# Edge stage of a graph layer: the tile loop written out, 32 gathers placed among the clears, one VectorE wait filled

**Profile.** The page is one execution under the profiler, slowest core; times in us unless marked ns, Lnnn a source line. Parts: engine busy times, 40 slices in busy tenths (PEclk is TensorE's granted clock), DMA queues, the critical chain, the costliest instruction groups (busy, mean ns, idle before and its releaser), DMA issues.

```text
span 2353.8 us, 39575 instructions
## 1 busy us (share of the span) xinstructions
PE 2118.7 (90%) x9840; PEld 1600.4 (68%) x9840; DVE 2148.2 (91%) x7506; ACT 1546.1 (66%) x3065; POOL 1758.2 (75%) x1203
## 2 busy tenths in 40 slices
PE   3766655999999999999999999997999998999997
PEld 3555534777777777777777777775777776777775
DVE  6999985899999999999999999995999998999998
ACT  4777753666666666666666666665777765777764
POOL 3211124788888888888888888886899999999998
PEclk8655567999999999999999999998999999999999
DMA  9999999777777777777777777777898987999885
GB/s 387 416 419 420 418 403 339 128 123 124 123 124 124 124 124 123 124 123 124 123 125 123 125 123 125 123 126 136 269 293 298 302 289 253 297 304 294 294 294 181
DMA packets 141175, 517.19 MB, mean 220 GB/s; under 512 B 20248, under 2 KB 20764, under 8 KB 109968
## 3 DMA queue, kind: packets, MB, share of 16 engines
q0 software_dynamic: 90096, 257.63, 52.3%
q1 hardware_dynamic: 50976, 258.38, 31.9%
HBM read 258.94 MB, written 256.98 MB: 219 GB/s over the span
## 4 chain that ended last, share of the span: by engine, by line
DMA 50%; POOL 39%; issue 9%; DVE 2%; POOLq 1%; PE 0%; ACT 0%; SPq 0%
DMA pre_gates<-pres,rows_u 35%; DMA pre_gates<-pres 15%; POOL pres L487 9%; POOL hs L531 6%; POOL hs L536 5%; POOL g L541 5%; POOL pre_gates L501 4%; POOL M L531 3%; POOL M L536 3%; POOL merge L541 2%; POOL more_results L541 2%; DVE psum L992 1%; POOLq L500 0%; DMA pres<-in_L_gnn_b_x2i 0%; DMA pres<-pre_gates 0%
## 5 line engine op out<-in xcount | busy, mean ns | idle before, releaser
L501 POOL DMA_INDIRECT pre_gates<-pres,rows_u x392 | 618.1, 1577 | 150.1 <-issue 120.1
L487 POOL DMA_INDIRECT pres<-in_x,gather_cols x392 | 387.8, 989 | 119.6 <-DMA pre_gates<-pres,rows_u 98.7
L1115 PE MATMUL psum<-Wh_hi,gT_hi 128*128 128x512 f32 (+1 forms) x782 | 327.9, 419 | 11.7 <-DVE gT_lo L983 7.5
L1115 PE MATMUL psum<-M_hi,gT_hi 128*128 128x512 f32 x784 | 327.5, 418 | 0.1
L1116 PE MATMUL psum<-Wh_lo,gT_hi 128*128 128x512 f32 (+1 forms) x782 | 312.3, 399 | 0.0
L1117 PE MATMUL psum<-Wh_hi,gT_lo 128*128 128x512 f32 (+1 forms) x782 | 312.1, 399 | 0.0
L1117 PE MATMUL psum<-M_hi,gT_lo 128*128 128x512 f32 x784 | 312.0, 398 | 0.0
L1116 PE MATMUL psum<-M_lo,gT_hi 128*128 128x512 f32 x784 | 310.8, 396 | 0.0
L624 ACT COPY pres<-psum 128x512 f32<-128x512 f32 x196 | 115.0, 587 | 286.8 <-DVE in_lo L858 286.8
L1077 PE MATMUL psum<-ident,hs 128*128 128x128 f32 (+1 forms) x782 | 185.8, 417 | 121.1 <-ACT hs L560 120.9
L466 POOL DMA_DIRECT2D pre_gates<-pres x93 | 50.9, 547 | 286.7 <-DMA pre_gates<-pres 286.6
(11 more groups left out here) (178 smaller groups left out, 5589.1 us busy)
## 6 DMA issues: line engine op xcount, KB each, us to landing
pre_gates<-pres POOLq DMA_DIRECT2D x98, 1024.0 KB, 11.7
pres<-pre_gates SPq DMA_DIRECT2D x97, 1024.0 KB, 6.4
xs<-in_x SPq DMA_DIRECT2D x50, 512.0 KB, 8.4
out<-g SPq DMA_DIRECT2D x49, 512.0 KB, 7.1
xs<-in_x SPq DMA_DIRECT2D x24, 1024.0 KB, 9.3
pres<-in_x SPq DMA_DIRECT2D x24, 1024.0 KB, 9.1
Wx<-in_x SPq DMA_DIRECT2D x24, 512.0 KB, 9.8
out<-merge SPq DMA_DIRECT2D x24, 512.0 KB, 8.0
```

The source lines that it names most:

```text
L487: nc.gpsimd.indirect_dma_start(out=xg[d][t % SLOTS], out_offset=None, in_=x, in_offset=bass.IndirectOffsetOnAxis(ap=gather_cols[:, t, d:d ...
L501: nc.gpsimd.indirect_dma_start(out=pre, out_offset=bass.IndirectOffsetOnAxis(ap=rows_u[:, t % SLOTS, d:d + 1], axis=0), in_=pre_new[d][t % ...
L1115: mm(to, left_hi, right_hi, start=first, stop=False)
```

**Old kernel.**

| | us |
|---|---|
| time, median of 3 (lowest, highest) | 2353.39 (2350.1, 2353.7) |
| the profiled execution, its span | 2355.46, 2353.8 |
| TensorE, VectorE, ScalarE, GpSimd busy | 2118.7, 2148.2, 1546.1, 1758.2 |
| first stage and start of the edges (0 to about 390) | DMA share 0.98 to 1.02 up to 380, 388 to 422 GB/s |
| edge tiles (scatters from 389.7 to 1635.7) | TensorE 99%, VectorE 91%, GpSimd 81%, ScalarE 65% busy and 124 GB/s between 600 and 1000 |
| last stage (from about 1640) | VectorE 97%, GpSimd 97% between 1700 and 2000 |

**Task.**

```python
h = jnp.maximum(_layernorm(x, axis=-1), 0.0)          # x: 50000 x 256
# gnn: batch norm of h over the nodes, then one step of messages
h = (feat - mean) * rsqrt(var + EPS) * gamma + beta
feat_in  = h @ W_in + b_in
feat_out = h @ W_out + b_out
a_in  = segment_sum(feat_in[src]  * iw[:, None], dst, num_segments=N)   # 25000 edges
a_out = segment_sum(feat_out[dst] * ow[:, None], src, num_segments=N)
xi = concatenate((a_in, a_out), axis=1) @ W_x2i + b_x2i
hh = h @ W_h2h
i_i, i_n = split(xi, 2, axis=1); h_i, h_n = split(hh, 2, axis=1)
g = sigmoid(i_i + h_i); new = tanh(i_n + h_n)
out = x + new + g * (h - new)
```

**Patch.** It concerns the edge stage and what borders on it.

- The hardware loop over tiles is gone; all 196 tiles are written out, on each engine.
- For the IN direction of 32 tiles (3, 9, 15, ..., 189) the gather goes into rows of `xs` and `hs`, the node slots of the first stage, which is over then; the two are now one tensor. 16 of these gathers stand among clears 25 to 28 of 32 (three clears each), 8 among the last two, 8 behind the last clear, ahead of the first scatter. The gathers of tiles 4 to 6 stand together behind clear group 28, where one pair had stood behind each group of clears.
- The last stage's first loads of x into `xs` (4 of the 8) wait until edge tile 141 has been read; the others stay.
- VectorE aggregates the variance right behind the statistics and does `split_s` and `move_rows` before it takes the reciprocal of ScalarE's square root.

```diff
--- before.py
+++ after.py
@@ -147,8 +147,8 @@
         A_rows = sb("A_rows", [P, ROWS, D])
         C_rows = sb("C_rows", [P, ROWS, D])
 
-        xs = sb("xs", [P, SLOTS, ROWS, D])
-        hs = sb("hs", [P, SLOTS, ROWS, D])
+        node_rows = sb("node_rows", [P, 2 * SLOTS, ROWS, D])
+        xs, hs = node_rows[:, 0:SLOTS], node_rows[:, SLOTS:2 * SLOTS]
 
         spare = [xs[:, k // 2].rearrange("p r f -> p (r f)")[:, (k % 2) * H2:(k % 2 + 1) * H2] for k in range(2 * SLOTS)]
         scaled, spare4 = spare[0:6], spare[6][0:4, :]
@@ -213,6 +213,11 @@
             return [flat_tile[:, k:k + ROWS * D].rearrange("p (r f) -> p r f", r=ROWS) for k in range(0, flat_tile.shape[1], ROWS * D)]
 
         results = groups_in(g) + groups_in(merge) + [more_results[:]]
+        xs_rows, hs_rows = ([half[:, b, j, :] for b in range(SLOTS) for j in range(ROWS)] for half in (xs, hs))
+        AHEAD_PART = 2 * ROWS
+        ahead_rows = hs_rows[0:AHEAD_PART] + xs_rows + hs_rows[AHEAD_PART:]
+        AHEAD_TILES = [3 + 6 * n for n in range(len(ahead_rows))]
+        assert AHEAD_TILES[-1] < TILES and len(hs_rows) == len(xs_rows) == 2 * AHEAD_PART
         x3 = groups_in(xs) + groups_in(Wx) + groups_in(Wh) + groups_in(edge_rows)
         h3 = groups_in(hs) + groups_in(M)
         assert len(results) == SLOTS and len(x3) == 2 * SLOTS and len(h3) == 6
@@ -259,6 +264,7 @@
             "scaled_ready weight_hi_ready weight_lo_ready halved_ready vec_saved spare_used")
 
         gathered = [sem(f"gathered_{b}") for b in range(SLOTS)]
+        ahead_in = [sem(f"ahead_in_{part}") for part in range(4)]
         cols_ready, idxT_ready = sems("cols_ready idxT_ready")
         estats_ready, evar_ready, estd_ready, erstd_ready, eln_ready, g_ready = sems(
             "estats_ready evar_ready estd_ready erstd_ready eln_ready g_ready")
@@ -301,13 +307,16 @@
 
         def over_tiles(engine, step):
 
-            for t in range(2 * SLOTS):
+            for t in range(TILES):
                 step(t, t // SLOTS, t % SLOTS)
-            with engine.Fori(2, TILES // SLOTS - 2) as i:
-                for b in range(SLOTS):
-                    step(i * SLOTS + b, i, b)
-            for t in range(TILES - 2 * SLOTS, TILES):
-                step(t, t // SLOTS, t % SLOTS)
+
+        def in_rows(t):
+
+            return ahead_rows[AHEAD_TILES.index(t)] if t in AHEAD_TILES else xg[IN][t % SLOTS]
+
+        def gathers_until(t):
+
+            return sum(1 if u in AHEAD_TILES else 2 for u in range(t % SLOTS, t + 1, SLOTS))
 
         def is_tile(t):
             return not isinstance(t, int) or 0 <= t < TILES
@@ -432,7 +441,10 @@
                     store3(g3.shifted(-2))
                     if g3.shifted(6).there:
                         load3("x", g3.shifted(6))
-            for group in range(len(x3)):
+            for group in range(SLOTS, len(x3)):
+                load3("x", Group(0, group))
+            sp.wait_ge(g_ready, AHEAD_TILES[3 * AHEAD_PART - 1] + 1)
+            for group in range(SLOTS):
                 load3("x", Group(0, group))
             for d in range(2):
                 sp.wait_ge(scattered[d], 16 * TILES)
@@ -483,6 +495,8 @@
             GATHERS_AHEAD = SLOTS + 3
 
             def gather(t, d):
+                if d == IN and t in AHEAD_TILES:
+                    return
                 before(pool, g_ready, t, SLOTS)
                 nc.gpsimd.indirect_dma_start(
                     out=xg[d][t % SLOTS], out_offset=None, in_=x,
@@ -507,14 +521,33 @@
             for t in range(SLOTS):
                 for d in range(2):
                     gather(t, d)
-            clears(8, 28)
+            clears(8, 25)
+
+            def gather_ahead(n):
+                nc.gpsimd.indirect_dma_start(
+                    out=ahead_rows[n], out_offset=None, in_=x,
+                    in_offset=bass.IndirectOffsetOnAxis(ap=gather_cols[:, AHEAD_TILES[n], IN:IN + 1], axis=0)).then_inc(
+                        ahead_in[n // AHEAD_PART], 16)
+
+            pool.wait_ge(hT_ready, GROUPS)
+            for i, first in enumerate((0, 4, 24, 28)):
+                for n in range(first, first + 4):
+                    gather_ahead(n)
+                clears(25 + i, 26 + i)
             for t in range(SLOTS, GATHERS_AHEAD):
                 for d in range(2):
                     gather(t, d)
-                clears(24 + t, 25 + t)
-            clears(31, CLEARS // CLEARS_AHEAD)
+            clears(29, 30)
+            pool.wait_ge(spare_used, 1)
+            for i, first in enumerate((8, 12)):
+                for n in range(first, first + 4):
+                    gather_ahead(n)
+                clears(30 + i, 31 + i)
+            assert CLEARS // CLEARS_AHEAD == 32
             for k, (r, n) in enumerate(REST_CLEARS):
                 pool.dma_start(pre_by_p[:, r * H2:(r + n) * H2], blank[:, 0:n * H2]).then_inc(rest_cleared, 16)
+            for n in range(16, 24):
+                gather_ahead(n)
             for t in range(TILES):
                 for d in range(2):
                     scatter(t, d)
@@ -641,7 +674,8 @@
                 if d == IN:
                     act.wait_ge(eln_ready, t + 1)
                     before(act, gT_ready, t, SLOTS)
-                ins = nc.scalar.activation(g[:, b, d, :], xg[d][b], ACT.Relu, bias=e_b[:, b, d:d + 1], scale=e_r[:, b, d:d + 1])
+                rows = xg[OUT][b] if d == OUT else in_rows(t)
+                ins = nc.scalar.activation(g[:, b, d, :], rows, ACT.Relu, bias=e_b[:, b, d:d + 1], scale=e_r[:, b, d:d + 1])
                 if d == OUT:
                     ins.then_inc(g_ready, 1)
 
@@ -870,10 +904,12 @@
                 v.scalar_tensor_tensor(s4[0:4, b].rearrange("p d r -> p (d r)"), s_hi[:, b % 2].bitcast(F32), row_masks[0:4, 1:2],
                                        s_ps, ALU.mult, ALU.add).then_inc(s4_ready, 1)
 
-            def spread_of(t, turn, b):
-                dve.wait_ge(gathered[b], turn * 32 + 32)
+            def spread_of(t, b):
+                dve.wait_ge(gathered[b], gathers_until(t) * 16)
+                if t in AHEAD_TILES[::AHEAD_PART]:
+                    dve.wait_ge(ahead_in[AHEAD_TILES.index(t) // AHEAD_PART], AHEAD_PART * 16)
                 for d in range(2):
-                    ins = v.bn_stats(e_stats[:, b, d, :], xg[d][b])
+                    ins = v.bn_stats(e_stats[:, b, d, :], xg[OUT][b] if d == OUT else in_rows(t))
                 ins.then_inc(estats_ready, 1)
 
             def variance(t, b):
@@ -942,17 +978,17 @@
                     merges(t + 3, (b + 3) % SLOTS)
                 if is_tile(t + 5):
                     stage(t + 5, (b + 5) % SLOTS)
-                if is_tile(t + 2):
-                    split_s(t + 2, (b + 2) % SLOTS)
                 if is_tile(t):
                     name_dummies(t, b)
                     split_in(t, b)
                 if is_tile(t + 4):
-                    spread_of(t + 4, turn + 1, b)
+                    spread_of(t + 4, b)
+                    variance(t + 4, b)
+                if is_tile(t + 2):
+                    split_s(t + 2, (b + 2) % SLOTS)
                 if is_tile(t):
                     move_rows(t, b)
                 if is_tile(t + 4):
-                    variance(t + 4, b)
                     e_factor(t + 4, b)
                 if is_tile(t):
                     name_rows(t, b)
```

**Estimate beforehand.** GpSimd's issuing was taken to set the pace of the edge tiles, 6.34 us each. The terms -40 + 7 - 2 + 1 = -34 us, with 2 us allowed for waiting scatters, gave -32 us: 2321 us, between 2310 and 2335.

**After the run.** Run time stayed within half a per cent, up by 0.16%.

| | before | changed |
|---|---|---|
| time, median (lowest, highest), 20 runs each | 2352.74 (2348.84, 2355.97) us | 2356.39 (2353.95, 2359.88) us |
| ratio to before, 95% interval | | 1.0016, 1.0010 to 1.0023 |
| span of the profiled execution | 2353.8 | 2353.7 |
| first scatter starts | 389.66 | 402.31 |
| from the first scatter's start to the last's | 1244.46 | 1235.42 |

The changed kernel is slower by 0.16%. 32 us of gain had been forecast. By the two traces the first scatter comes 12.65 us later and the edge tiles give back 9.04: +3.6 us, as much as the medians differ by (3.65). Part of this agreement is luck: these are single traces, and in the four other ones of kernels without early gathers the first scatter started anywhere from 387.61 to 390.54 us.

A forecast was written before the change was run, and what follows sets the result against it.

The forecast's parts named there:

- The step that failed: Edge tiles: with one gather fewer in six tiles GpSimd needs 6.13 us per tile, over TensorE's 6.05; nearly all reaches the end.
- scatters that wait for the one before where no gather lies between: Edge tiles lacking a gather: an allowance of 2 us, turning the sum of -34 us into -32 us.
- 23 x 128 KB at full bandwidth: Before the first scatter: 24 gathers ahead of the last clears, 0.3 us each at about 410 GB/s; 23 more cost 7 us.
- the last eight gathers cost nothing: Behind the last clear: 10.3 us of issue fit into the 11.5 us in which GpSimd waits for the clears.
- Later loads of x: Middle of the edge stage: four of the last stage's eight loads come there, an estimated 1 us lost.
- The estimate of 2 us back at the start: First scatters: only four of eight loads for the last stage now contend with them, an estimated 2 us back.
- The rival of the forecast: Edge tiles: written-out code fetched late beside the scatters loses 0.25 us over 180 tiles, 45 us: 2366 us; slower had 0.04.
- priced the written-out loop at nothing: Edge tile loop: unrolling costs nothing, as GpSimd's steps are as long in the unrolled tiles at either end.
- The price of nothing for VectorE's order: Edge tiles: other work in the square root wait takes VectorE from 6.19 to about 5.85 us; no term in the sum.
- 31 gathers fewer, the wait between scatters included: Edge stage: 31 gathers of 1.29 us leave GpSimd's stream, 40.0 us gained, with 2 us allowed for waiting scatters.

**Why the prediction was wrong.**

The forecast was 2321 us, a gain of 32 us. The kernel took 2356.39 us instead of 2352.74, 3.65 us more.

**The main cause: a missing gather frees only half of its time, since two scatters of one direction can't follow closely.** The step that failed says: with one gather fewer in six tiles GpSimd needs 6.34 - 1.29/6 = 6.13 us per tile, and nearly all of that reaches the end. It adds up only the times in which GpSimd issues. Each scatter also waits until the one before it in its direction has landed, that is, until its data is in the table and its semaphore says so. The chain of waits in the changed kernel has the figures (start, duration, what; POOLq is GpSimd's sequencer):

```profile
418.76 4.85 DMA pre_gates<-pres,rows_u
423.62 0.02 issue
423.64 0.04 POOLq L514
423.68 0.71 issue
424.39 1.44 POOL pre_gates L515
```

It is 4.85 us from the scatter's start to its landing and some 0.8 us more to the start of the next, 5.6 to 5.7 us in all. In a full tile, with two gathers between, GpSimd's own issuing takes 6.35 us and the wait is hidden behind it. In a short tile, with one gather left out, the issuing would take 5.07 us and the wait stands open. The 31 short tiles took 5.71 us in the mean, so each saves some 0.63 us instead of 1.29: 20 us instead of 40.

The proof is a kernel in which the two scatters behind each missing gather add into another table and do not wait. Its short tiles took 5.05 us, which is a saving of 1.30 us each, the 40 us of the forecast. It took 2333.65 us: its ratio to the kernel before is 0.9932 and the changed kernel's 1.0016, so it is 0.84%, some 20 us, faster than the changed one. The Trainium skill, in "DMA: Bandwidth & Descriptors", section "Rules for kernel authors", says that an accumulating DMA may lose another's write to the same bytes and that one has to wait for the earlier one's semaphore; by that rule the wait can't just be dropped while both go into one table. This kernel shows what the wait costs here, not what dropping it would do to the sums.

The forecast did allow 2 us for "scatters that wait for the one before where no gather lies between". This named the mechanism and missed its size by a factor of ten. The trace of before had the figure, in its last tiles, which have no gathers at all:

```profile
1608.77 1.54 POOL L501 DMA_INDIRECT pre_gates<-pres,rows_u  x1 [2.20 <-DMA pre_gates<-pres,rows_u]
1611.10 1.55 POOL L501 DMA_INDIRECT pre_gates<-pres,rows_u  x1 [0.80 <-DMA pre_gates<-pres,rows_u]
1614.37 1.55 POOL L501 DMA_INDIRECT pre_gates<-pres,rows_u  x1 [1.72 <-DMA pre_gates<-pres,rows_u]
```

It is 5.60 us from one scatter to the next of its direction, with GpSimd idle in between (5.43 to 5.60 in four such tiles). While both go into one table and wait for each other, that is about the floor of a tile, however many gathers are taken out.

**The start came 12.65 us later, not 7.** The mechanism was right: without its 32 early gathers the changed kernel had its first scatter at 390.5 instead of 402.3 us and took 2341.17 us, a ratio of 0.9964 to the kernel before, 0.52% or some 12 us less than the changed one. The size was priced as 23 x 128 KB at full bandwidth. But between 320 and 380 us the DMA engines moved 387 instead of 407 GB/s, 1.2 MB less. 3.0 MB more to move at 387 GB/s is 7.8 us, and 1.2 MB not moved is 3 more. The remaining 2 us or so are not placed. Part may be the six gathers of tiles 4 to 6, which now stand together: in the kernel without early gathers no clear was issued for over 7 us while they were, and the DMA share fell to 0.66. And single traces of kernels without early gathers differ by up to 2.9 us in this start (387.6 to 390.5). The loss of throughput has two parts. While the engines are busy they move less: the three kernels with the 24 gathers come to some 385 GB/s per full share, those without to some 405. And at times they run dry, it seems because GpSimd issues gathers and clears in one stream with three clears in flight: in two other kernels with these gathers, one gather of 4.06 and 5.00 us was followed by 4 us at a DMA share of 0.70 and 0.66. Smaller pieces are a likely reason for the first part, but no run tried that.

That the last eight gathers cost nothing was right: without them the first scatter stayed at 402.5 us and the ratio to the kernel before at 1.0018 (1.0008 to 1.0027).

**Later loads of x cost 5.4 us, not 1.** Beside four loads of 512 KB, started together, a scatter landed after 10.98 us instead of 4.85; that tile takes 11.76 instead of 6.38 us. The estimate of 2 us back at the start, for four loads fewer there, came out about right: the first three tiles took 22.1 us instead of 24.8. The third of them is a short tile and owes 0.7 us to its missing gather, which leaves 2.0. That these come from the loads was not tried alone.

**A full tile takes 6.38 instead of 6.35 us**: 0.03 us in some 150 tiles, near 5 us that the forecast didn't have. The time stands in GpSimd's own instructions, a gather of 1.01 instead of 0.99 us; without the early gathers it is split, 1.00 us for a gather and 1.58 instead of 1.57 for a scatter, and the tile is as long. Neither the written-out loop, nor VectorE's order, nor both together do it (6.35 us in all three), and not the early gathers themselves, without which it stayed 6.38. What of the rest does it (the joined tensor, the four semaphores, the steps that differ from tile to tile) was not tried and stays open.

The rival of the forecast, that code of the written-out loop comes late and costs 45 us, did not occur. The forecast priced the written-out loop at nothing, and alone it gave a ratio of 1.0011 (1.0001 to 1.0020), 0.2 to 4.7 us. The price of nothing for VectorE's order was right (1.0007, 0.9997 to 1.0016): GpSimd's issuing sets the pace of a full tile, and VectorE then waited for gathers instead.

Term by term, in us, the measured ones from one trace of each kernel:

| | forecast | measured |
|---|---|---|
| 31 gathers fewer, the wait between scatters included | -40 + 2 | -19.7 |
| later first scatter | +7 | +12.65 |
| four loads fewer at the start | -2 | -2.0 |
| the tile beside the four later loads | +1 | +5.4 |
| the other 155 tiles (full tiles 4.7, uneven ones 1.8) | 0 | +6.5 |
| the last tiles | 0 | +0.8 |
| sum | -32 | +3.6 |

**What to carry to other kernels.**

Where an engine issues work in a loop, its issue times are only one of the limits: look also for the distance between two DMAs of which one waits for the other, and read it where nothing else fills the gap (the loop's tail). What is taken out of such a loop is worth only the distance down to the next limit, tile by tile, and not on average. Work that is moved in among transfers on full DMA engines can cost more than its bytes: here 24 gathers of 128 KB cost 12.65 us where their bytes alone are 7 to 8, in part, it seems, because the engine that issues them is late with the transfers that keep the DMA engines full. Eight more behind the last of those transfers, for which nothing soon waits, cost nothing that could be seen.

**What the runs showed of the hardware that I had not expected.**

- An accumulating scatter of 128 rows of 2 KB landed 4.8 to 4.9 us after its start (the medians of the traces), and the next that waited for it started 0.7 to 0.8 us later. The Trainium skill, in "DMA: Bandwidth & Descriptors", section "Anatomy of one DMA — SWDGE (gpsimd) path", states a fit of about 2.0 us and the bytes at 436 GB/s per DMA. By it 256 KB would be an estimated 2.6 us. No row here splits the measured 4.8 us, of which GpSimd's own 1.57 us is a part, so the measured figure is the one to use.
- Beside four loads of 512 KB started together, such a scatter landed after 10.98 us.
- With 24 gathers of 1 KB rows among the clears, the window from 320 to 380 us moved 387, 374 and 365 GB/s in three traces, at a DMA share of 1.00, 0.97 and 0.95. It was 407 at 1.00 in the kernel before and 396 at 0.98 without the early gathers.
- Written-out code of 196 tiles instead of a loop of four cost 0.2 to 4.7 us of 2352, and its trace shows none of it between the first scatter and the last (1243.69 us against 1244.46).
